# Attention with a second exponential on ScalarE, outputs three steps behind, and the key loop written out

## What was changed

A new function `paired_attention` takes the place of the first call of `attention`. `e`, `phi` and `plo` have four buffers, the scores still two. ScalarE reads the scores twice: once for the float32 `e`, once for the first 640 of the 1,024 columns of the float16 `phi`, and the score buffer is free after the second. VectorE casts the other 384 columns and subtracts all 1,024 as before. The apply stands three steps behind its score. The three copies of the output each release their own PSUM bank. TensorE's 32 key steps are written out for both items of a pair, with constant addresses; ScalarE and VectorE loop over four steps. The matmuls are the same in number and shape.

```diff
+    LAG = 3
+    EB = 4
+    CA = 640
...
+            def score(it, kt, k, first):
+                g = it * NT + kt
+                cols = slice(kt * P, (kt + 1) * P)
+                par = kt % 2
+                if not first:
+                    pe.wait_ge(exp_done, g - 1)
...
+            def apply(it, kt, k):
+                g, x, first = it * NT + kt, kt % EB, kt == 0
+                pe.wait_ge(lo_done, g + 1 + EB)
+                if first:
+                    pe.wait_ge(v_in[k], (it - k) * 8 + 16)
+                for q in range(QS):
+                    if first and q % OB == 0:
+                        pe.wait_ge(o_copied, it * NOB + q // OB + 1)
...
+            def step(i, last):
+                for k in range(2):
+                    it = 2 * i + k
+                    for kt in range(NT):
+                        ahead = kt + LAG
+                        if ahead < NT:
+                            score(it, ahead, k, False)
+                        elif not (last and k == 1):
+                            if ahead == NT:
+                                begin(it + 1, 1 - k)
+                            score(it + 1, ahead - NT, 1 - k, False)
+                        apply(it, kt, k)
...
+            def weigh(it, kt, x):
+                g, par = it * NT + kt, x % 2
+                act.wait_ge(scored, g + 1)
+                act.wait_ge(lo_done, g + 1)
+                nc.scalar.activation(e[:, x, :], psS[:, par, :], ACT.Exp, scale=scale / W_SCALE).then_inc(high_done, 1)
+                act.wait_ge(applied, g + 1)
+                nc.scalar.activation(phi[:, x, 0:CA], psS[:, par, 0:CA], ACT.Exp, scale=scale / W_SCALE).then_inc(exp_done, 1)
...
+                    if not (last and k == 1):
+                        for x in range(LAG):
+                            weigh(it + 1, x, x)
+                    act.wait_ge(applied, (it + 1) * NT + EB)
+                    act.wait_ge(o_read, it + 1)
+                    for b in range(NOB):
+                        q0, q1 = b * OB, min(QS, b * OB + OB)
+                        nc.scalar.activation(o[:, k, q0:q1, :], psO[:, b, 0:(q1 - q0) * VC].rearrange("p (q c) -> p q c", c=VC), ACT.Copy).then_inc(o_copied, 1)
...
+            def split(it, kt, x):
+                g = it * NT + kt
+                dve.wait_ge(high_done, g + 1)
+                dve.wait_ge(applied, g + 1)
+                nc.vector.tensor_copy(phi[:, x, CA:QB], e[:, x, CA:QB]).then_inc(rest_done, 1)
+                dve.wait_ge(rest_done, g + 1)
+                dve.wait_ge(exp_done, g + 1)
+                nc.vector.tensor_tensor(plo[:, x, :], e[:, x, :], phi[:, x, :], ALU.subtract).then_inc(lo_done, 1)
...
-        attention(nc, sh, maskD, d, c, scale, "at", False, flag1)
+        paired_attention(nc, sh, maskD, d, c, scale, flag1)
```

More of the change, by code:

```diff
@@ L1522, in _, with paired_attention, load, load_mask @@
                 raise_flag(nc, dve, link, good[:].rearrange("p a n -> p (a n)"), bad, flag, bad_ready, bad_spread)
+def paired_attention(nc, sh, maskD, d, c, scale, flag):
+    NT, H, dh, N, VC, QB, QS = sh.NT, sh.H, sh.dh, sh.N, sh.VC, sh.QB, sh.QS
+    NI = sh.NB * H
+    OB = 3
+    NOB = -(-QS // OB)
+    HD = QS // 2
+    MC = 4
+    MT = NT // MC
+    LAG = 3
+    EB = 4
+    CA = 640
+    MASK_INC = 16
+    ITEM_INC = 16 * 6
+    assert QB == 1024 and NT % EB == 0 and NI % 2 == 0
+    with ExitStack() as ctx:
+        s = Scope(nc, ctx, "at")
+        mask = s.sb("mask", [P, QS, N], F16)
+        ks = s.sb("ks", [P, 2, N], F16)
+        v = s.sb("v", [P, 2, NT * VC], F16)
+        qa = s.sb("qa", [P, 2, QB], F16)
+        qb = s.sb("qb", [P, 2, QB], F16)
+        e = s.sb("e", [P, EB, QB], F32)
+        phi = s.sb("phi", [P, EB, QB], F16)
+        plo = s.sb("plo", [P, EB, QB], F16)
+        o = s.sb("o", [P, 2, QS, VC], F32)
+        onum = s.sb("onum", [P, QS, dh], F32)
+        oinv = s.sb("oinv", [P, NI, QS], F32)
+        good = s.sb("good", [P, 2, NI * QS], F32)
+        bad = s.sb("bad", [P, 3], F32)
+        att = s.sb("att", [P, 2, QS, dh], F32)
+        psS = s.ps("psS", [P, 2, QB])
+        psO = s.ps("psO", [P, NOB, 512])
+        mask_in = [s.sem(f"mask_in{m}") for m in range(MC)]
+        item_in = [s.sem(f"item_in{k}") for k in range(2)]
+        v_in = [s.sem(f"v_in{k}") for k in range(2)]
+        scored = s.sem("scored")
+        exp_done = s.sem("exp_done")
+        high_done = s.sem("high_done")
+        rest_done = s.sem("rest_done")
+        lo_done = s.sem("lo_done")
+        applied = s.sem("applied")
+        bad_ready = s.sem("bad_ready")
+        bad_spread = s.sem("bad_spread")
+        o_copied = s.sem("o_copied")
+        o_read = s.sem("o_read")
+        att_ready = s.sem("att_ready")
+        att_out = [s.sem(f"att_out{k}") for k in range(2)]
+        chain = s.sem("chain")
+        waited = s.sem("waited")
+        block = s.block()
+        @block.sync
+        def _(sp):
+            for k in range(2):
+                sp.sem_inc(att_out[k], 16)
+            def load(it, k):
+                b, h = it // H, it % H
+                qcols, hrows = ds(b * QB, QB), ds(h * dh, dh)
+                parts = [(ks[0:dh, k, :], d.khi[hrows, :]), (ks[dh:P, k, :], d.klo[hrows, :])]
+                parts += [(q[r:r + dh, k, :], of[hrows, qcols]) for q, of in ((qa, d.qhi), (qb, d.qlo)) for r in (0, dh)]
+                for to, of in parts:
+                    sp.dma_start(to, of).then_inc(item_in[k], 16)
+                sp.dma_start(v[:, k, :], d.v[ds(h, 1)].rearrange("o p c -> (o p) c")).then_inc(v_in[k], 16)
+            def step(i, last):
+                for k in range(2):
+                    it = 2 * i + k
+                    b, h = it // H, it % H
+                    sp.wait_ge(att_ready, it + 1)
+                    sp.dma_start(d.att[ds(b * QB, QB), ds(h * dh, dh)].rearrange("(q p) d -> p q d", p=P), att[:, k]).then_inc(att_out[k], 16)
+                    if not last:
+                        load(it + 2, k)
+            load(0, 0)
+            sp.wait_ge(mask_in[0], MASK_INC)
+            load(1, 1)
+            in_pairs(sp, NI // 2, step)
+            for k in range(2):
+                sp.wait_ge(att_out[k], 16 * (NI // 2) + 16)
+        @block.gpsimd
+        def _(pool):
+            def load_mask(b, m):
+                cols = slice(m * MT * P, (m + 1) * MT * P)
+                pool.dma_start(mask[:, :, cols], maskD[ds(b * QS, QS), :, cols].rearrange("q p n -> p q n")).then_inc(mask_in[m], 16)
+            for m in range(MC):
+                if m == 1:
+                    pool.wait_ge(item_in[0], ITEM_INC)
+                load_mask(0, m)
+            if sh.NB > 1:
+                with pool.Fori(1, sh.NB) as b:
+                    for m in range(MC):
+                        pool.wait_ge(scored, (b * H - 1) * NT + (m + 1) * MT)
+                        load_mask(b, m)
+            spread_bad(nc, pool, bad, bad_ready, bad_spread)
+        @block.tensor
+        def _(pe):
+            pe.sem_inc(applied, EB)
+            def score(it, kt, k, first):
[4 more added lines that the diff above has]
+                    pe.wait_ge(exp_done, g - 1)
+                if kt % MT == 0:
+                    pe.wait_ge(mask_in[kt // MT], (it // H) * MASK_INC + MASK_INC)
+                halves = [slice(f * 512, (f + 1) * 512) for f in range(2)]
+                for q in halves:
+                    for part in (qa, qb):
+                        nc.tensor.matmul(psS[:, par, q], ks[:, k, cols], part[:, k, q], start=part is qa, stop=False)
+                for f, q in enumerate(halves):
+                    mm = nc.tensor.matmul(psS[:, par, q].rearrange("p (q n) -> p q n", n=P), c.mask_ident[:],
+                                          mask[:, f * HD:(f + 1) * HD, cols], start=False, stop=True)
+                mm.then_inc(scored, 1)
+            def apply(it, kt, k):
[6 more added lines that the diff above has]
+                        pe.wait_ge(o_copied, it * NOB + q // OB + 1)
+                    o_cols = psO[:, q // OB, (q % OB) * VC:(q % OB + 1) * VC]
+                    qc = slice(q * P, (q + 1) * P)
+                    nc.tensor.matmul(o_cols, phi[:, x, qc], v[:, k, kt * VC:(kt + 1) * VC], start=first and q % OB == 0, stop=False, skip_group_check=True)
+                    mm = nc.tensor.matmul(o_cols[:, 0:dh + 1], plo[:, x, qc], v[:, k, kt * VC:kt * VC + dh + 1], start=False, stop=False, skip_group_check=True)
+                mm.then_inc(applied, 1)
+            def begin(it, k):
+                pe.wait_ge(item_in[k], (it - k) * (ITEM_INC // 2) + ITEM_INC)
+            def step(i, last):
+                for k in range(2):
+                    it = 2 * i + k
+                    for kt in range(NT):
[7 more added lines that the diff above has]
+                        apply(it, kt, k)
+            begin(0, 0)
+            for kt in range(LAG):
+                score(0, kt, 0, kt < 2)
+            in_pairs(pe, NI // 2, step)
+        @block.scalar
```

(50 more changed lines are left out.)

## The computation

```python
q = einsum('nd,hdk->hnk', h, Wqs); k = einsum('nd,hdk->hnk', h, Wks); v = einsum('nd,hdk->hnk', h, Wvs)
scores = einsum('hqk,hmk->hqm', q, k) * 64 ** -0.5
scores = scores + 0.01 * eye - 1e16 * (1.0 - adj)
att = softmax(scores, axis=-1)
x = x + einsum('hqm,hmk,hko->qo', att, v, Wo)
```

## The kernel as it stood

| | us |
|---|---|
| median of 3 runs | 3243.62 (3243.5 to 3245.21) |
| span of the profiled execution | 3241.0 |
| TensorE (PE) busy | 3063.5 (95%) |
| VectorE (DVE) busy | 2441.9 (75%) |
| ScalarE (ACT) busy | 1415.7 (44%) |
| attention, first to last score matmul | 1029.7 to 3117.7 |

### Profiler output for the unedited kernel

The page is one execution under the profiler, slowest core; times in us unless marked ns, Lnnn a source line. Parts: engine busy times, 40 slices in busy tenths (PEclk is TensorE's granted clock), DMA queues, the critical chain, the costliest instruction groups (busy, mean ns, idle before and its releaser), DMA issues. The chain is left out here.

```text
span 3241.0 us, 82426 instructions
## 1 busy us (share of the span) xinstructions
PE 3063.5 (95%) x30384; PEld 2019.0 (62%) x30384; DVE 2441.9 (75%) x2874; ACT 1415.7 (44%) x1592; POOL 39.3 (1%) x57
## 2 busy tenths in 40 slices
PE   5979999969996999999999999999999999999989
PEld 2568888854443666666666666666666666666644
DVE  5533343433333999999999999999999999999964
ACT  3622222223332555555555555555555555555531
POOL 0000000010000000000000000000000000000000
PEclk9989999989998999999999999999999999999989
DMA  3056666653326211212221112411121322111135
GB/s 120 0 212 232 231 233 228 227 177 120 120 88 197 60 36 36 71 36 90 85 63 44 36 36 54 156 36 36 50 57 36 113 68 65 36 36 36 39 139 176
DMA packets 128533, 316.92 MB, mean 98 GB/s; under 512 B 43168, under 2 KB 67744, under 8 KB 112096
## 3 DMA queue, kind: packets, MB, share of 16 engines
q1 hardware_dynamic: 116224, 268.80, 26.5%
q0 software_dynamic: 12256, 47.45, 4.4%
HBM read 232.26 MB, written 83.95 MB: 98 GB/s over the span
## 5 line engine op out<-in xcount | busy, mean ns | idle before, releaser
L1453 ACT ACTIVATE at_e<-at_psS 128x1024 f32<-128x1024 f32 x1024 | 1048.2, 1024 | 1026.4 <-PE at_psS L1389 974.3
L1489 DVE TENSOR_TENSOR at_plo<-at_e,at_phi 128x1024 f16<-128x1024 f32 x1024 | 1254.7, 1225 | 35.0
L1400 PE MATMUL at_psO<-at_v,at_phi 128*128 (+1 forms) x8192 | 854.1, 221 | 34.8 <-DVE at_plo L1489 26.2
L1400 PEld LDWEIGHTS at_psO<-at_v,at_phi 128*128 128x128 f16 x8192 | 736.5, 97 | 181.6 <-issue 68.4
L1401 PE MATMUL at_psO<-at_v,at_plo 128*128 (+1 forms) x8192 | 826.4, 193 | 0.0
L1385 PE MATMUL at_psS<-at_qa,at_ks 128*128 128x512 f16 x2048 | 776.8, 379 | 26.1 <-DMA at_qb<-q_low 24.9
L1401 PEld LDWEIGHTS at_psO<-at_v,at_plo 128*128 128x128 f16 x8192 | 727.8, 98 | 110.9
L1385 PE MATMUL at_psS<-at_qb,at_ks 128*128 128x512 f16 x2048 | 777.0, 379 | 0.0
L1487 DVE CAST at_phi<-at_e 128x1024 f16<-128x1024 f32 x1024 | 712.2, 696 | 79.1 <-ACT at_e L1453 25.4
L1389 PE MATMUL at_psS<-at_mask,all_mask_ident 128*128 (+1 forms) x2048 | 609.9, 379 | 0.0
L585 PE MATMUL ga_psO<-l_emx,ga_colsT 128*128 128x260 f16 x4096 | 459.0, 273 | 0.0
(11 more groups left out here) (112 smaller groups left out, 1116.5 us busy)
## 6 DMA issues: line engine op xcount, KB each, us to landing
ga_rows<-in_adj SPq DMA_DIRECT2D x32, 2048.0 KB, 8.7
at_v<-v_parts SPq DMA_DIRECT2D x32, 1032.0 KB, 8.1
mask_tiles<-ga_mask SPq DMA_DIRECT2D x32, 1024.0 KB, 10.5
at_mask<-mask_tiles POOLq DMA_DIRECT2D x16, 2048.0 KB, 8.8
at_ks<-k_high SPq DMA_DIRECT2D x32, 512.0 KB, 5.2
at_ks<-k_low SPq DMA_DIRECT2D x32, 512.0 KB, 6.9
v_parts<-qkv_v SPq DMA_DIRECT2D x64, 129.0 KB, 2.0
l0v_xm<-in_x SPq DMA_DIRECT2D x8, 1024.0 KB, 5.4
```

The source lines that it names most:

```text
L1400: nc.tensor.matmul(o_cols, phi[:, par, qc], v[:, k, ds(kt * VC, VC)], start=first and q % OB == 0, stop=False, skip_group_check=True)
L1453: nc.scalar.activation(e[:, par, :], psS[:, par, :], ACT.Exp, scale=scale / W_SCALE).then_inc(exp_done, 1)
L1489: nc.vector.tensor_tensor(plo[:, par, :], e[:, par, :], phi[:, par, :], ALU.subtract).then_inc(lo_done, 1)
```

## On the chip

New time over old: 1.0146, so slower.

The changed kernel takes 3290.78 us (median of 4 runs, 3283.95 to 3298.81) against 3243.56 us: 1.0146 times the time before, 95% interval 1.0129 to 1.0162. It is slower by 47 us; I had forecast 23 us less.

The account below looks back on a forecast made before the run. TensorE was taken to bound the attention at 2.00 us a key step, unchanged. Savings of 0.75 us at each of 31 item boundaries, 23 us, took 3243.56 us to 3220 us, 8 times in 10 between 3203 and 3242.

Parts of the forecast that it names:

- Code that is loaded as it runs: TensorE's written-out key loop must be fetched while running and might stop TensorE; no steady row spoke for it.
- the strongest way to slower: TensorE stopping for instructions in the written-out key loop: 1 us every eight steps, 128 us, time about 3350 us.
- all ways to slower: Whole kernel slower by over 0.2%, chance 0.15; instruction fetching was the strongest way named.
- The steady step: Attention inside an item: TensorE sets 2.00 us a step over 1,024 steps; lightening VectorE gains nothing there.
- The end of an item: At 31 item boundaries: 1.30 us lost; division hides, copies hold TensorE about 0.55 us; 0.75 us saved each.
- VectorE without slack: At an item's end: VectorE, needing 1.92 us a step, has no slack while also dividing the old item's output.
- the 0.64 us estimated from the copies: ScalarE's added 640 columns each step: about 0.64 us, making 1.66 us in all, still under 2.00.

## Looking back

### Why the prediction was wrong

**The main cause.** The changed kernel is slower because TensorE's loop over 15 pairs of items, with its key steps written out, is too long to stay loaded, and each of its 14 jumps back to the head waits for code. The jump takes 3.7 to 6.6 us in the trace where it took 0.2 us, and TensorE stands idle 2.7 to 5.6 us and then, after 11 of these 14 stops, runs one or two steps partly at the clock's lower level (two steps in 6.72 us in place of 3.99, after the stop that ended at 2110 us). Together it is 66.6 us, 4.76 us a jump. With the loop written out alone in the kernel before, the time rose to 3302.4 us; with the changed kernel's 16 pairs written out, so that nothing jumps, it fell to 3210.7 us; with a short loop of four steps in the changed kernel it was 3234.1 us and no stop was longer than 0.37 us. The bodies that stayed loaded had 24 steps of code for a pair, those that did not had 64; no length between them was run. The Trainium skill's page "Runtime: NRT & Kernel Launch", section "Instruction fetch mechanics", says that a taken branch whose target lies outside the current two-page window forces a fetch before execution goes on; the trace agrees for the long body, at 3.7 to 6.6 us a jump. The same section gives TensorE room for 2,048 instructions; by that figure an estimate agrees too, since 64 written-out steps have 64 x 44 = 2,816 matmuls and weight loads, and the 24 steps of code for a pair before, whose jump took 0.2 us, had 1,056.

**Code that is loaded as it runs.** This is the step that failed. The forecast's sum put the fetching of the written-out code at nothing, because no steady row spoke for it; measured, it is 66.6 us. The forecast named it only as the strongest way to slower, as a stop of 1 us in every eight steps, at 3350 us, and gave all ways to slower a chance of 0.15. That form was wrong too: running straight on costs nothing, for the kernel without jumps loaded 3.23 MB of code and waited for none. What mattered was not the density of the code but that a loop came back to a head no longer held. How often could be counted from the diff, 14 times; the price of 4.76 us stood in no row before.

**The steady step.** That TensorE bounds it at 2.00 us, and that lighter work on VectorE gains nothing inside an item, was right: 1,024 steps of 1.995 us are 2043 us, and the attention of the fastest variant, without jumps and with one exponential, took 2044 us (1029.1 to 3072.7).

**The end of an item.** Forecast was that TensorE loses 1.30 us at each of the 31 boundaries between items, that the division would hide once an apply stands three steps behind its score, and that the copies, now behind a longer step on ScalarE, would still hold TensorE for 0.55 us: 0.75 us gained per boundary, 23 us. The mechanism was right and the size too small; it was 1.02 us and 31.6 us. The loss of before was read at one boundary only, but every second one lost 1.58 us, and the hold by the later copies was 0.42 us.

**VectorE without slack.** The forecast gave VectorE, at 1.92 of 2.00 us a step, no slack to make up the division. It has some: behind schedule it takes 1.87 us a step, because the next cast begins some 0.1 us before the end shown for the subtraction, and in the kernel before this could already be read after a boundary:

```profile
2017.97 0.69 DVE L1487 CAST at_phi<-at_e 128x1024 f16<-128x1024 f32 x1 [0.47 <-DVE at_att L1509]
2018.70 1.23 DVE L1489 TENSOR_TENSOR at_plo<-at_e,at_phi 128x1024 f16<-128x1024 f32 x1
2019.84 0.69 DVE L1487 CAST at_phi<-at_e 128x1024 f16<-128x1024 f32 x1
```

With a single exponential and no jumps the time is 3198.2 us, 12.4 us under the kernel with the second one, and the attention is 11.0 us shorter: ScalarE's extra 0.70 us a step brings VectorE nothing that it needs, and pushes the copies back, which is the 0.42 us of each boundary (31 x 0.42 = 13 us).

**The sum.** 31.6 us gained at the boundaries and 66.6 us lost at the jumps make 35.0 us, and the attention grew by 34.7 us. A further 7.1 us lie in the first layer, whose code is unchanged: the transposes of its adjacency rows began for the last time at 674.0 us in place of 666.2, and VectorE waited 286.8 us for those rows from memory in place of 272.3. This point varied from 663.6 to 679.8 us over the kernels run here, and what sets it stays open.

### What to carry to other kernels

Here, writing out a loop's body paid only where the code was then run through once (3210.7 us); under an outer loop that jumped back it cost more than the whole change gained. Before writing out a loop, see whether the whole body between two jumps stays loaded: look at the duration of the loop's branch and at the packets of the instruction queue, and multiply by the number of passes. Before an engine is relieved, see how fast it runs when it has a backlog; here VectorE took 1.87 us a step where it was thought to need 1.92 and more. With three steps of distance, four buffers and the copies released by bank its division hid completely, and the work moved to ScalarE only delayed what stood behind it.

### What the runs showed of the hardware

- Stops at the jump were longer where transfers ran: 5.60, 4.30 and 5.48 us at 1578, 2110 and 2644 us, every fourth pair, when the next block's mask is loaded, against 2.70 to 3.20 us elsewhere. With the loop written out alone the same three places had the longest stops, 5.12 to 5.41 us. The two coincide; no run took the transfers away.
- A stop can cost more than its length. After the 4.30 us at 2106 us the granted clock was 0.50 (1.2 GHz), and the next two steps took 6.72 us in place of 3.99. After the 2.70 us at 2907 us it stayed at 1.00, and steps were 2.00 us at once. After the first stop, at 1174 us and of the same 2.70 us, it was 0.52, and the next step took 3.67 us; so the length of the stop alone does not decide it, and what does stays open. The steps after the stop at 2907 us:

```profile
2909.82 0.39 PE L1640 MATMUL at_psS<-at_qa,at_ks 128*128 128x512 f16 x1 [2.70 <-issue]
...
2911.82 0.38 PE L1640 MATMUL at_psS<-at_qa,at_ks 128*128 128x512 f16 x1
...
2913.83 0.38 PE L1640 MATMUL at_psS<-at_qa,at_ks 128*128 128x512 f16 x1
```

- Addresses of the stationary operand that are worked out in a register anew for each matmul were not free on TensorE: with `phi` and `plo` addressed so, pairs of applies came 0.23 to 0.27 us apart in place of 0.09, and a step took 2.98 us on average in place of 2.00, with 15,202 register instructions on the two lines of the apply against 896 with constant buffers.
- The second exponential of 640 columns took 0.698 us, near the 0.64 us estimated from the copies.
